# A graph-attention layer: each 2 MB row tile of the adjacency in one transfer instead of four

## The edit

One load of 128 rows x 4096 columns takes the place of four loads of 128 x 1024, with one semaphore for each buffer. In the loop it is issued behind the fourth transpose of the tile whose buffer it fills, where the quarters were issued behind one transpose each. Tiles 2 and 3 are loaded when half and all of the groups of `x` have been transposed. VectorE waits for the whole tile before it scales any part of it.

```diff
--- before.py
+++ after.py
@@ -136,7 +136,7 @@
 
         w_loaded = [sem(f"w_loaded{n}") for n in range(3)]
         x_loaded = [sem(f"x_loaded{g}") for g in range(GROUPS)]
-        adj_loaded = [[sem(f"adj_loaded{b}_{q}") for q in range(PAIRS)] for b in range(ABUFS)]
+        adj_loaded = [sem(f"adj_loaded{b}") for b in range(ABUFS)]
         res_loaded = [sem(f"res_loaded{b}") for b in range(2)]
         stored = sem("stored")
         ident_step = sem("ident_step")
@@ -224,27 +224,24 @@
 
         @block.sync
         def _(sp):
-            def load_adj(i, j, q):
+            def load_adj(i, j):
 
                 row = (UNROLL * i + j) * P
-                sp.dma_start(prob[:, j % ABUFS, q * PAIR:(q + 1) * PAIR],
-                             adj[bass.ds(row, P), q * PAIR:(q + 1) * PAIR]).then_inc(adj_loaded[j % ABUFS][q], 16)
+                sp.dma_start(prob[:, j % ABUFS, :], adj[bass.ds(row, P), :]).then_inc(adj_loaded[j % ABUFS], 16)
 
             sp.dma_start(x_rows[:, 0], x_groups[0]).then_inc(x_loaded[0], 16)
             sp.dma_start(w_in[:, 0, :, :], w_v.rearrange("(c p) n -> p c n", p=P)).then_inc(w_loaded[0], 16)
             for g in range(1, GROUPS):
                 sp.dma_start(x_rows[:, g], x_groups[g]).then_inc(x_loaded[g], 16)
                 if g == 3:
-                    for q in range(PAIRS):
-                        load_adj(0, 0, q)
-            for q in range(PAIRS):
-                load_adj(0, 1, q)
+                    load_adj(0, 0)
+            load_adj(0, 1)
             for t in range(2):
                 sp.dma_start(x_out[:, t, :], x_tiles[t]).then_inc(res_loaded[t], 16)
-            for g in range(GROUPS):
-
-                sp.wait_ge(ht_full, g + 1)
-                load_adj(0, 2 + g // PAIRS, g % PAIRS)
+            for b in (2, 3):
+
+                sp.wait_ge(ht_full, (b - 1) * GROUPS // 2)
+                load_adj(0, b)
 
             def await_count(semaphore, count):
 
@@ -277,16 +274,16 @@
             for t in range(2):
                 for q in range(PAIRS):
                     transpose_pair(0, t, q)
-                    load_adj(0, t + ABUFS, q)
+                load_adj(0, t + ABUFS)
             store_tile(0, 0)
 
             def tile(i, j, ahead):
                 for q in range(PAIRS):
                     transpose_pair(i, j, q)
-                    if ahead:
-                        load_adj(i, j + ABUFS, q)
                     if q == 1:
                         load_residual(i, j)
+                if ahead:
+                    load_adj(i, j + ABUFS)
                 store_tile(i, j - 1)
 
             def turn(i, v, more):
@@ -914,7 +911,7 @@
 
             def scale_pair(t, q):
 
-                dve.wait_ge(adj_loaded[t][q], 16)
+                dve.wait_ge(adj_loaded[t], 16)
                 if q == 0:
                     start = LOWEST
                 else:
@@ -931,7 +928,7 @@
 
 
                 j = FIRST + 2 * n + second
-                dve.wait_ge(adj_loaded[j % ABUFS][b], lin(i, 16, 16 * (j // ABUFS + 1)))
+                dve.wait_ge(adj_loaded[j % ABUFS], lin(i, 16, 16 * (j // ABUFS + 1)))
                 if not isinstance(i, int):
                     stand_alone()
                 v = prob[:, j % ABUFS, b * PAIR + half * BANK:b * PAIR + (half + 1) * BANK]
```

## The program it belongs to

```python
h = jnp.maximum(_layernorm(x, axis=-1), 0.0)      # x: 4096 x 256, float32
HQ = h @ W_Q                                      # W_*: 256 x 256
HK = h @ W_K
scores = jnp.einsum('nd,md->nm', HQ, HK)
scores = scores * adj / sqrt(256)                 # adj: 4096 x 4096, float32
attn = jax.nn.softmax(scores, axis=1)
return x + attn @ (h @ W_V)
```

## The kernel as it stood

| | before |
|---|---|
| time, median of 3 runs | 722.38 us |
| the profiled execution: time, span | 723.56 us, 721.8 us |
| TensorE busy, whole span | 692.6 us (96%) |
| TensorE busy between 160 and 640 us | 477.15 of 480 us |
| VectorE, ScalarE busy, whole span | 494.9 us (69%), 433.0 us (60%) |
| adjacency loads | 128 of 512 KB, median 4.6 us from issue to landing |
| transposes | 128, from issue to landing 3.6 / 4.9 / 7.5 us (least, median, most) |
| ScalarE's casts idle until a transpose landed | 15.3 us, 17 times |

### Its profile

The page is one execution under the profiler, slowest core; times in us unless marked ns, Lnnn a source line. Parts: engine busy times, 40 slices in busy tenths (PEclk is TensorE's granted clock), DMA queues, the critical chain, the costliest instruction groups (busy, mean ns, idle before and its releaser), DMA issues. The chain is left out here.

```text
span 721.8 us, 12016 instructions
## 1 busy us (share of the span) xinstructions
PE 692.6 (96%) x3904; PEld 384.0 (53%) x3904; DVE 494.9 (69%) x1008; ACT 433.0 (60%) x665; POOL 147.3 (20%) x157
## 2 busy tenths in 40 slices
PE   3888999999999999999999999999999999999986
PEld 2665555555545555555555555555555555555543
DVE  6796654777667667767677667767677667767752
ACT  4576524566556655666566665666566665667481
POOL 0599960200203020200303030200203020200000
PEclk9899999999999999999999999999999999999999
DMA  9833973999999999999999999999989999996485
GB/s 324 304 98 87 199 180 101 209 198 210 214 231 209 224 210 236 228 222 215 233 208 224 199 224 235 224 216 220 227 214 221 211 227 219 222 208 161 107 168 131
DMA packets 298952, 147.92 MB, mean 205 GB/s; under 512 B 269488, under 2 KB 282544, under 8 KB 298928
## 3 DMA queue, kind: packets, MB, share of 16 engines
q1 hardware_dynamic: 298384, 147.09, 92.5%
q10 hardware_dynamic: 544, 0.52, 0.2%
HBM read 76.28 MB, written 4.19 MB: 112 GB/s over the span
## 5 line engine op out<-in xcount | busy, mean ns | idle before, releaser
L535 PE MATMUL ps_o<-v_hl,parts_t 128*128 128x512 f16 x1024 | 347.3, 380 | 5.3 <-DMA parts_t<-parts 5.3
L537 PE MATMUL ps_o<-v_hl,parts_t 128*128 128x256 f16 x1024 | 279.9, 273 | 0.0
L975 DVE TENSOR_TENSOR parts<-prob,parts 128x1024 f16<-128x1024 f32 x128 | 161.7, 1263 | 130.1 <-ACT parts L755 130.1
L535 PEld LDWEIGHTS ps_o<-v_hl,parts_t 128*128 128x128 f16 x1024 | 100.4, 98 | 126.7 <-DMA parts_t<-parts 7.3
L745 ACT ACTIVATE prob<-prob,exp_bias,exp_scale 128x1024 f32<-128x1024 f32 x128 | 158.7, 1240 | 1.1
L755 ACT CAST parts<-prob 128x1024 f16<-128x1024 f32 x128 | 133.9, 1046 | 18.0 <-DMA parts_t<-parts 15.3
L789 ACT COPY ps_s<-ps_s 128x512 f32<-128x512 f32 x56 | 31.9, 570 | 179.5 <-DVE p_max L939 174.7
L939 DVE CUSTOM_DVE_ANT_0 prob<-ps_s,prob,p_max 128x512 f32<-128x512 f32 x154 | 115.1, 747 | 25.8 <-issue 19.5
L537 PEld LDWEIGHTS ps_o<-v_hl,parts_t 128*128 128x128 f16 x1024 | 100.5, 98 | 35.1
L370 POOL TENSOR_TENSOR gf<-gf 128x128 f32<-128x128 f32 x14 | 9.5, 682 | 457.1 <-ACT gf L763 457.1
L476 PE MATMUL ps_s<-ht_hi,ga 128*128 128x512 f16 x168 | 63.8, 380 | 2.7 <-DVE p_max L939 2.4
(11 more groups left out here) (122 smaller groups left out, 810.1 us busy)
## 6 DMA issues: line engine op xcount, KB each, us to landing
prob<-in_adj_dram SPq DMA_DIRECT2D x128, 512.0 KB, 4.6
prob<-in_x_dram SPq DMA_DIRECT2D x8, 512.0 KB, 8.6
x_out<-in_x_dram SPq DMA_DIRECT2D x32, 128.0 KB, 4.4
out_dram<-x_out SPq DMA_DIRECT2D x32, 128.0 KB, 4.2
parts_t<-parts SPq DMA_TRANSPOSE x128, 4.9
w_in<-in_L_gnn_W_Q_dram ACTq DMA_DIRECT2D x1, 256.0 KB, 4.9
w_in<-in_L_gnn_W_V_dram SPq DMA_DIRECT2D x1, 256.0 KB, 5.6
w_in<-in_L_gnn_W_K_dram ACTq DMA_DIRECT2D x1, 256.0 KB, 6.0
```

The lines of the kernel that those rows point to most:

```text
L535: nc.tensor.matmul(ps_o[:, j % 2, :], parts_t[:, q, 0, col, :], v_hl[:, m, :], start=(m == 0), stop=False)
L537: last = nc.tensor.matmul(ps_o[:, j % 2, 0:D], parts_t[:, q, 1, col, :], v_hl[:, m, 0:D], start=False, stop=(m == TILES - 1))
L975: nc.vector.tensor_tensor(parts[:, q % 2, 1, :], prob[:, j % ABUFS, q * PAIR:(q + 1) * PAIR], parts[:, q % 2, 0, :], ALU.subtract).then_in ...
```

## A guess before measuring

TensorE was taken to bound the loop, busy 477.15 of 480 us. A 3.3 us delay less slack, 1.3 to 2 us a tile over some 26 tiles, adds 35 to 50 us to 722: 760 us, 8 in 10 between 730 and 795.

## On the chip

The edit cost 4.2% of the run time.

The changed kernel takes 751.19 us (median of 4 runs, 749.82 to 753.41), the kernel before 721.69 us beside it (4 runs): 29.5 us more, ratio 1.0421, 95% interval 1.0397 to 1.0445.

A forecast was written before the change was run, and what follows sets the result against it.

The forecast's parts named there:

- the next tile's first transpose comes late: In the main loop, the transpose issued at 326.05 behind the whole load lands near 334.3 instead of 331.0, about 3.3 us later.
- The delay passes through the two-deep buffer and the third cast: ScalarE's third cast, at 331.04, waits for that transpose; VectorE takes the cast up in order before the scaling TensorE needs.
- The price to TensorE: Delay of about 3.3 us, less slack, costs TensorE 1.3 to 2 us a tile; over some 26 tiles, 35 to 50 us.
- about 1 us at the cast and up to 1 us further on: Slack in the chain from ScalarE's third cast to TensorE, taken off the delay of about 3.3 us a tile.
- starts to move only then: The next tile's first transpose, issued at 326.05, moves only once the whole load ahead in the one queue ends, about 330.4.
- Waiting for the whole tile adds little: A pair's second row tile is first needed at 332.55 and its load lands near 330.4 to 332, just in time.
- The first stage: Before the main loop, it loads the same bytes in the same order long before use, so nothing changes there.
- The counter-case: Transposes without a load between them get 1.25 us faster each, slack holds the rest, 722 us stays; within 0.3% had 0.10.

## Review

### Why the prediction was right, and where it was not

The main cause of the 29.5 us: the adjacency tile's 2 MB go through the DMA engines in one burst, just ahead of the next tile's first transpose. That transpose takes SyncE a median 6.2 us to issue instead of 2.9, and lands 8.3 us after its issue instead of 5.0. The buffer of split probabilities holds two quarters, so ScalarE's cast of the third quarter waits for it, 2.9 us a tile, and VectorE, which works in order, passes the delay on: TensorE loses 1.02 us of every 21.3 us tile. Of the 17.5 us that TensorE was idle more in 480 us of the loop, 10.3 us were waits for VectorE and 6.9 us its own waits for a transposed quarter. With that buffer four quarters deep and everything else of the change left in, the kernel took 726.84 us instead of 751.19; with the load in two halves behind the second and fourth transpose it took 721.92 us.

- **Slower, because TensorE bounds the loop and the next tile's first transpose comes late: right.** The forecast was 760 us, in 730 to 795; 751.19 us was measured. The transpose was forecast to land 8.3 us after its issue, 3.3 us later than before; the median over tiles 4 to 28 was 8.3 us, against 5.0 us before.
- **The delay passes through the two-deep buffer and the third cast: right in the main.** Deepening the buffer took ScalarE's wait for transposes from 67.8 us to none in 480 us of loop, TensorE's wait for VectorE from 12.7 to 2.1 us, and what the change costs from 29.5 to 3.6 us. The forecast left out that TensorE itself also waits for the late transposed quarter: 7.4 us of the 480 in the changed kernel, and still 5.1 us with the deeper buffer.
- **The price to TensorE, 1.3 to 2 us a tile, 35 to 50 us in all: too high.** A tile lost 1.02 us, 26.6 us in all. The delay of 3.3 us was right, so what was mis-sized is the slack: about 1 us at the cast and up to 1 us further on had been taken off, and the chain absorbed 3.3 - 1.02 = 2.3 us. Roughly 0.6 us of these were absorbed ahead of the cast, whose waits grew by 2.7 us a tile, and 1.6 us behind it. The slack ahead of the cast was overlooked: before the change the cast at 331.04 us was read as waiting for the transpose issued at 326.05 us, which had landed 3.9 us after its issue, 1.1 us before the cast (a median 0.7 us over tiles 4 to 28). The sum itself gives 1.3 to 2.3 us a tile (3.3 less 1, less 0 to 1), or 34 to 60 us over 26 tiles, and was written down narrower.
- **The transpose "starts to move only then", because one queue carries loads and transposes in order: the outcome was right, the reason too narrow.** With the whole load on ScalarE's queue a transpose issued 0.08 us ahead of the load took 8.17 us to issue, one issued 3.1 us behind the load took 6.54 us, and the kernel took 775.29 us. What the two queues share are the DMA engines; whether anything else that they share takes part stays open.
- **Waiting for the whole tile adds little: right.** With that wait added to the kernel before, and the quarters where they were, it took 722.68 us against 722.41. The first stage cost nothing either.
- **The counter-case, that transposes free of a load ahead get faster and the slack absorbs the rest: half of it happened.** The median issue of a transpose fell from 2.79 to 1.63 us, but those three of a tile's four had hardly been waited for (ScalarE waited 8.4 us for all transposes in 480 us before), and the one behind the load got slower.
- **Not forecast: the single transfer is itself worth something.** With four quarters issued together at the same place the kernel took 770.49 us. So the place costs 48 us, and one transfer instead of four gives 19 us of it back. The Trainium skill, "DMA: Bandwidth & Descriptors", section "Bandwidth", advises transfers of 1 MiB or more. The runs agree for loads at one place, 751.19 us with one transfer against 770.49 us with four; against four quarters spread between the transposes, 722 us, the one large transfer loses. The fall of the queue's share of the DMA engines' time from 92.5% to 74.8% is no gain of the size: with the four quarters together it was 75.3%.

### What to carry to other kernels

Before merging transfers, look at which transfer comes next on the same DMA engines and is soon waited for. Compare the time of the merged burst (here some 5 us for 2 MB at about 400 GB/s) with how late that transfer may come, not with the average load of the queue. A second queue was no way round it here: with the load on ScalarE's queue the kernel took 775.29 us. If the merged load is wanted, split it to fit the slack (two halves cost nothing here) or deepen the buffer that the late transfer holds; here the room for the deeper buffer came from leaving out two blocks of low halves that the exact scores need.

### What the runs showed of the hardware

- A DMA transpose of a quarter took SyncE 1.6 us to issue with nothing ahead, a median 6.2 us behind a 2 MB load in its own queue, and with the load in ScalarE's queue 6.54 us when issued 3.1 us after it and 8.17 us when issued 0.08 us before it. SyncE's next issue came only after that.
- For 2 MB behind the same transpose, the cast that waited for the next transpose started a median 11.3 us after the issue of one transfer, and 11.8 us after the first issue of four.
- The same 147.09 MB took 92.5% and 88.8% of the DMA engines' time in two runs with loads of 512 KB between the transposes, 75.3% in loads of 512 KB issued four together, 78.1% in two loads of 1 MB and 74.8% in one of 2 MB. The kernel's time followed none of it: 722.4, 722.7, 770.5, 721.9 and 751.2 us.
